# Graph layer on one core: output products split into eight parts of w, more of them run beside the scoring, the rest as plain f32 products

**Profile.** One profiled execution on the slowest core, in us unless ns is written; L12 is line 12 of the kernel. 1 busy time (PEld: TensorE's weight loads), 2 busy tenths in 40 slices (PEclk: granted clock), 3 DMA queues, 4 the chain that ended last, 5 costly groups with the idle time before them and its releaser, 6 DMA issues.

```text
span 3223.5 us, 29318 instructions
## 1 busy us (share of the span) xinstructions
PE 2688.0 (83%) x10690; PEld 1829.5 (57%) x10690; DVE 2604.7 (81%) x1425; ACT 1493.3 (46%) x1494; POOL 1169.8 (36%) x577
## 2 busy tenths in 40 slices
PE   1345678999999998888899999999999958767775
PEld 1222233344777776555577777667777636655664
DVE  7988888777989997999988788888888837656664
ACT  1210000002777775444566666666666545444552
POOL 0000000000000000000166666455555688888887
PEclk8677899999999999999999999999999989888887
DMA  9999999898999883000044444333433478787773
GB/s 362 357 358 371 373 371 362 341 342 313 356 344 348 333 318 132 0 0 1 29 150 152 154 153 148 129 124 138 140 137 140 163 272 323 283 296 265 291 292 123
DMA packets 150030, 748.45 MB, mean 232 GB/s; under 512 B 16529, under 2 KB 49554, under 8 KB 65938
## 3 DMA queue, kind: packets, MB, share of 16 engines
q1 hardware_dynamic: 131906, 722.65, 59.8%
q0 software_dynamic: 8192, 16.79, 1.7%
q10 hardware_dynamic: 9808, 7.34, 0.7%
HBM read 725.75 MB, written 20.97 MB: 232 GB/s over the span
## 4 chain that ended last, share of the span: by engine, by line
PE 45%; DVE 21%; POOL 17%; DMA 10%; issue 5%; ACT 1%; SPq 0%; DVEq 0%; POOLq 0%; ACTq 0%
POOL gat L586 14%; DMA ring<-at_blocks 9%; PE psum L1107 7%; DVE i_all L1022 6%; PE psum L1196 6%; DVE v_all L1015 5%; PE psum L1197 5%; PE psum L1200 5%; PE psum L1231 4%; PE psum L1232 3%; PE psum L1240 3%; DVE acc L875 3%; DVE ring_lo L906 3%; PE psum L1147 3%; PE psum L1203 3%
## 5 line engine op out<-in xcount | busy, mean ns | idle before, releaser
L577 POOL TENSOR_TENSOR ring_lo<-ring,a_hi 128x1024 fp32r<-128x1024 f32 x256 | 617.0, 2433 | 755.7 <-ACT a_hi L748 755.7
L769 ACT ACTIVATE row<-psum,nsq_col 128x1536 f32<-128x1536 f32 (+1 forms) x384 | 534.7, 1398 | 520.6 <-PE psum L1203 443.0
L1015 DVE MAX8 v_all<-row 128x8 f32<-128x8192 f32 x64 | 556.0, 8688 | 183.3 <-ACT row L769 183.3
L875 DVE TENSOR_TENSOR acc<-acc,ring 128x2048 f32<-128x2048 f32 x224 | 513.9, 2294 | 81.0 <-DMA ring<-at_blocks 75.2
L1022 DVE FIND_INDEX8 i_all<-v_all,row 128x8 uint32<-128x8192 f32 x64 | 555.8, 8684 | 0.0
L1107 PE MATMUL psum<-ring,hw 128*128 128x512 f32 x896 | 442.2, 651 | 117.7 <-DMA ring<-at_blocks 117.5
L586 POOL DMA_INDIRECT gat<-w_table,i_all x256 | 456.0, 1781 | 75.7 <-issue 75.7
L1196 PE MATMUL psum<-z_hi 128*128 128x512 f32 x1024 | 437.8, 428 | 47.1 <-ACT row L769 45.2
L566 POOL TENSOR_TENSOR diag<-ident,deg 128x512 f32<-128x512 f32 x16 | 28.3, 1769 | 1198.6 <-PE psum L1175 1118.5
L1197 PE MATMUL psum<-z_lo,z_hi 128*128 128x512 f32 x1024 | 409.7, 400 | 0.0
L1107 PEld LDWEIGHTS psum<-ring,hw 128*128 128x128 f32 x896 | 181.4, 208 | 368.2 <-issue 277.8
(11 more groups left out here) (133 smaller groups left out, 3626.1 us busy)
## 6 DMA issues: line engine op xcount, KB each, us to landing
ring<-at_blocks SPq DMA_DIRECT2D x592, 1024.0 KB, 5.1
ring_more<-at_blocks SPq DMA_DIRECT2D x64, 1024.0 KB, 5.9
partials<-part_out SPq DMA_DIRECT2D x32, 256.0 KB, 2.0
part_in<-partials SPq DMA_DIRECT2D x32, 256.0 KB, 6.5
hw_table<-hw_out ACTq DMA_DIRECT2D x4, 1024.0 KB, 8.8
xs<-x SPq DMA_DIRECT2D x16, 256.0 KB, 6.9
gat<-w_table,i_all POOLq DMA_INDIRECT x256, 5.0
out<-outs SPq DMA_DIRECT2D x16, 256.0 KB, 6.2
```

The costliest lines, as they stand in the source:

```text
L577: nc.gpsimd.tensor_tensor(block_lo[:, here], block[:, here], high3(k, hf).bitcast(f32), ALU.subtract).then_inc(pool_lo_made, 1)
L769: nc.scalar.activation(rows[t % 2][:, start * SLAB:(start + size) * SLAB], bank(GROUP_BANKS * (n % 2), size), ACT.Identity, scale=2.0, bia ...
L875: nc.vector.tensor_tensor(acc[:, :], acc[:, :], ring[:, pos % RING, :], ALU.add).then_inc(added, 1)
L1015: nc.vector.max(v_all[:, t, :], rows[t % 2][:, :]).then_inc(max_found, 1)
```

**Starting point.**

- median of 3 runs: 3225.87 us (3219.74 to 3227.97)
- profiled execution: time, span: 3226.6 us, 3223.5 us
- busy share PE, DVE, ACT, POOL: 83%, 81%, 46%, 36%
- DVE MAX8 x64, FIND_INDEX8 x64, mean: 8.69 us, 8.68 us
- first MAX8 starts, last MAX8 starts, last FIND_INDEX8 ends: 1269.8, 2561.3, 2582.6 us
- PE granted clock, 1617 to 2065 us and 2720 to 3200 us: 1.00, 0.85 of full speed
- PE busy in these stretches: 448.0 of 448, 357.5 of 480 us
- POOL low part of half a block, mean: 2.43 us
- POOL share of the chain that ended last, from 2500 us on: 62.8% in the gathers

**Task.**

```python
def reference(x, adj, W1, b1, W2, b2):
    h = maximum(layernorm(x), 0)                       # x: 8192 x 128
    lap(A, v): d = 1/sqrt(A.sum(-1)); return d[:,None] * (A @ (d[:,None]*v))
    z  = leaky_relu(lap(adj, h) @ W1 + b1, 0.1)        # adj: 8192 x 8192 f32
    S  = exp(-sqrt(pairwise_sq_distance(z) + 1e-10) / 2)
    S  = where(rank_in_row(S) < 4, S, 0)               # the 4 nearest of each row
    return x + lap(S + adj, h) @ W2 + b2
```

**Change tried.** w is cut into 8 parts of 8 tiles, not 4 of 16. Five parts are early (160 blocks), from tile 12 on in five runs of tiles; 4 blocks, not 8, are held back to the end of the scoring. The partial sums of parts 1 to 4 are added to those of part 0 in DRAM, by DMAs with an adding write that GpSimd issues. The 96 late blocks are read from a ring of 12 blocks as plain f32 products, with no high and low parts on ScalarE, VectorE or GpSimd. The gather buffers are four, not two; x and b2 lie in them as a fifth and sixth addend, so that GpSimd's addition of b2 to x goes; ScalarE scales the gathered rows in 16 small activations for each slab, and VectorE sums the six addends by one reduction.

```diff
-PARTS = 4
+PARTS = 8
-EARLY_PARTS = 2
+EARLY_PARTS = 5
-RUNS = ((PART_TILES + 4, 41), (43, TILES))
-HELD = 8
+RUNS = ((12, 22), (22, 33), (33, 43), (43, 54), (54, TILES))
+HELD = 4
-LATE_RING = 8
-LATE_HIGHS = 8
-POOL_LOWS = EARLY_BLOCKS + HELD
+LATE_RING = 12
+GATS = 4
+ADDENDS = TOPK + 2
...
 @block.gpsimd
+            def add_part(group):
+                slab = group % SLABS
+                pool.wait_ge(part_saved, group + 1)
+                part_kept(pool, group - 2)
+                nc.gpsimd.dma_start(partials[:, slab * SLAB:(slab + 1) * SLAB], part_out[:, group % 2, :],
+                                    accum_op=ALU.add).then_inc(part_added[group % 2], 16)
-            for k in range(POOL_LOWS):
+            for k in range(EARLY_BLOCKS):
...
+                group, i = divmod(k - 3, PART_QUADS)
+                if i == PART_QUADS - 1 and group >= SLABS:
+                    add_part(group)
+            for group in range((EARLY_BLOCKS - 3) // PART_QUADS, EARLY_GROUPS):
+                add_part(group)
...
-            pool.wait_ge(w_stored, 16 * PARTS)
+            pool.wait_ge(w_stored, 16 * (EARLY_PARTS + 2))
             for slab in range(SLABS):
-                if slab >= 2:
-                    pool.wait_ge(near_made, slab - 1)
+                if slab >= GATS:
+                    pool.wait_ge(near_made, slab - GATS + 1)
                 for c in range(QT):
                     for k in range(TOPK):
                         nc.gpsimd.indirect_dma_start(
-                            gat[slab % 2][:, c, k, :], None, w_table[:, :],
+                            gat[slab % GATS][:, c, k, :], None, w_table[:, :],
...
-                pool.wait_ge(xs_loaded[slab % 2], 16 * (slab // 2 + 1))
-                nc.gpsimd.tensor_tensor(xs[slab % 2][:, :, :], xs[slab % 2][:, :, :],
-                                        b2all[:, :].unsqueeze(1).to_broadcast([P, QT, D]), ALU.add).then_inc(xs_made, 1)
...
 @block.scalar
+            for slab in range(SLABS):
+                g = gat[slab % GATS]
+                act.wait_ge(gathered[slab % GATS], 16 * GATHERS * (slab // GATS + 1))
...
+                for c in range(QT):
+                    for k in range(TOPK):
+                        ins = nc.scalar.activation(g[:, c, k, :], g[:, c, k, :], ACT.Copy,
+                                                   scale=kern[:, slab * QT + c, k:k + 1])
+                ins.then_inc(near_scaled, 1)
...
 @block.vector
-            for k in range(POOL_LOWS, READS3):
-                low_parts3(k)
-                for stage in range(4):
-                    if k - 7 - stage in final3:
-                        output(final3.index(k - 7 - stage), stage)
+            add_early(0)
             for slab in range(SLABS):
+                if slab + 1 < SLABS:
+                    add_early(slab + 1)
+                sum_near(slab)
+                output(slab)
...
 @block.tensor
+            def product_late(k):
+                slab, q = blocks3[k]
+                first, last = q == late_quads[0], q == late_quads[-1]
+                pe.wait_ge(w_made, EARLY_PARTS + (1 if q < QUADS - PART_QUADS else 2))
+                if first and slab < 4:
+                    pe.wait_ge(score_saved, TILES * NCHUNKS)
+                elif first:
+                    pe.wait_ge(oT_made, slab - 3)
+                arrived3(pe, k)
+                for c in range(QT):
+                    ins = nc.tensor.matmul(bank(slab % 4), w_late[:, q * QT + c - EARLY_TILES, :],
+                                           block3(k)[:, c * SLAB:(c + 1) * SLAB], start=first and c == 0,
+                                           stop=last and c == QT - 1)
+                ins.then_inc(late_done, 1)
```

More of the change, by code:

```diff
@@ L91, in build @@
     READS2 = len(blocks2)
-    assert READS1 % RING == 0 and READS2 % RING == 0 and PART_QUADS == RING == QT
+    assert READS1 % RING == 0 and READS2 % RING == 0
     late_quads = range(EARLY_PARTS * PART_QUADS, QUADS)
+    LATE_PER_SLAB = len(late_quads)
     blocks3 = [(slab, part * PART_QUADS + i) for part in range(EARLY_PARTS) for slab in range(SLABS)
                for i in range(PART_QUADS)]
-    blocks3 += [(slab, q) for half in (late_quads[:PART_QUADS], late_quads[PART_QUADS:]) for slab in range(2)
+    blocks3 += [(slab, q) for half in (late_quads[:-PART_QUADS], late_quads[-PART_QUADS:]) for slab in range(2)
                 for q in half]
@@ L147, in build @@
         z_hi = at(r1, "z_hi", [P, N], f32r)
-        ring_more = at(r1, "ring_more", [P, LATE_RING - RING, BLOCK])
-        ring_more_lo = at(r1, "ring_more_lo", [P, LATE_RING - RING, BLOCK], f32r)
+        ring_more = [at(r1, "ring_more0", [P, RING, BLOCK])]
         r2 = room(4 * N)
@@ L158, in build @@
         z_lo = at(r2, "z_lo", [P, N], f32r)
-        a_hi_late = at(r2, "a_hi_late", [P, LATE_HIGHS, HALF], f32r)
+        ring_more.append(at(r2, "ring_more1", [P, RING, BLOCK]))
         r3 = room(4 * N)
@@ L163, in build @@
         row0 = at(r3, "row0", [P, N])
-        w_late = [at(r3 + 16384 * i, f"w_late{i}", [P, PART_TILES, D]) for i in range(2)]
-        w_late_lo = [at(r3 + 16384 * i, f"w_late_lo{i}", [P, PART_TILES, D], f32r) for i in range(2)]
-        w_late_hi = [at(r3 + 16384 * i + 8192, f"w_late_hi{i}", [P, PART_TILES, D], f32r) for i in range(2)]
+        w_late = at(r3, "w_late", [P, TILES - EARLY_TILES, D])
+        oT = [at(r3 + 12288 + 2048 * i, f"oT{i}", [P, SLAB]) for i in range(2)]
+        GAT_BYTES = 4 * QT * ADDENDS * D
+        outs = [at(r3 + 16384 + GAT_BYTES + 2048 * i, f"outs{i}", [P, QT, D]) for i in range(2)]
         r4 = room(4 * N)
@@ L169, in build @@
         row1 = at(r4, "row1", [P, N])
[L170 to L174, removed]
+        part_in = [at(r4 + 2 * GAT_BYTES + 2048 * i, f"part_in{i}", [P, SLAB]) for i in range(GATS)]
         rows = [row0, row1]
@@ L178, in build @@
         ring_lo = at(r5, "ring_lo", [P, RING, BLOCK], f32r)
-        a_hi = sb("a_hi", [P, HIGHS, HALF], f32r)
+        r6 = room(4 * HIGHS * HALF)
+        a_hi = at(r6, "a_hi", [P, HIGHS, HALF], f32r)
+        gat = [at(offset, f"gat{i}", [P, QT, ADDENDS, D])
+               for i, offset in enumerate((r4, r4 + GAT_BYTES, r3 + 16384, r6))]
         nsq = sb("nsq", [P, SLABS // QT * SLAB], bf16)
@@ L190, in build @@
         sq_mid = at(r7 + 15360, "sq_mid", [P, SLAB], bf16)
[L191 to L194, removed]
+        w_part = [at(r7 + 8192 * i, f"w_part{i}", [P, PART_TILES, D]) for i in range(2)]
+        w_part_lo = [at(r7 + 8192 * i, f"w_part_lo{i}", [P, PART_TILES, D], f32r) for i in range(2)]
+        w_part_hi = [at(r7 + 8192 * i + 4096, f"w_part_hi{i}", [P, PART_TILES, D], f32r) for i in range(2)]
+        near = at(r7, "near", [P, QT, D])
         v_all = sb("v_all", [P, TILES, 8])
@@ L258, in build @@
         hw2_stored = sem("hw2_stored")
-        hw2_loaded = sem("hw2_loaded")
+        hw2_loaded = [sem(f"hw2_loaded{i}") for i in range(2)]
+        hw2_late_loaded = sem("hw2_late_loaded")
         folded = sem("folded")
@@ L370, in group_of, with part_kept, late @@
             return k // PART_QUADS
-        def lows_before(k):
-            return (READS2 + k - POOL_LOWS) * HALVES
+        def part_kept(eng, group):
+            if group < SLABS:
+                eng.wait_ge(part_stored[group % 2], 16 * (group // 2 + 1))
+            else:
+                eng.wait_ge(part_added[group % 2], 16 * ((group - SLABS) // 2 + 1))
+        def late(k):
+            return k - EARLY_BLOCKS
         def part_slice(part):
@@ L448, in load3 @@
                     sp.wait_ge(halves, (READS2 - RING + k + 1) * HALVES + HALF_CREDIT)
[L449 to L452, removed]
+                elif k < EARLY_BLOCKS:
+                    sp.wait_ge(halves, products3(k - RING))
+                elif late(k) < LATE_RING - RING:
                     sp.wait_ge(score_ps, TILES * NCHUNKS)
[L454 to L456 removed]
+                elif late(k) < LATE_RING:
+                    sp.wait_ge(halves, products3(EARLY_BLOCKS - RING + slot))
+                else:
+                    sp.wait_ge(late_done, late(k) - LATE_RING + 1)
+                sp.dma_start(block3(k), at_blocks[slab, q, :, :]).then_inc(block_loaded[slot], 16)
             def load_hw2(part):
[L459 to L463, removed]
+                sp.dma_start(w_part[part % 2][:, :, :], hw2_tiles[:, part_slice(part), :]).then_inc(hw2_loaded[part % 2], 16)
             def store_part(group):
[L466 removed]
                 sp.wait_ge(part_saved, group + 1)
[L468 to L469 removed]
+                sp.dma_start(partials[:, group * SLAB:(group + 1) * SLAB],
+                             part_out[:, group % 2, :]).then_inc(part_stored[group % 2], 16)
             for k in range(RING):
@@ L475, in _ @@
             load_hw2(0)
-            store_w(0)
+            load_hw2(1)
             for k in range(RING, EARLY_BLOCKS):
[L478 to L481, removed]
                 load3(k)
[L483 to L489, removed]
```

(119 more changed lines are left out.)

175 lines of the change are left out of this document (50 added, 125 removed).

**Estimate beforehand.** The prediction took PE to bound the scoring from tile 20 on, then GpSimd's gathers the end. Its terms, 6 - 17 - 25 + 12 + 4 = -20 us, gave 3204 us, 8 times in 10 between 3165 and 3250.

**Outcome.** Run time went down by 5.6%.

| | before | after |
|---|---|---|
| median | 3224.07 us (3219.74 to 3227.97, 4 runs) | 3042.34 us (3036.76 to 3046.24, 4 runs) |
| ratio | | 0.9435, 95% interval 0.9415 to 0.9455 |
| span of the profiled execution | 3223.5 us | 3034.7 us |

The account below looks back on a forecast made before the run.

Parts of the forecast that it names:

- Scoring longer, +68 us by PE's time: Scoring, bound by PE from tile 20 on and by VectorE's searches in tiles without blocks: 1309 us before, 1377 after.
- -25 us for VectorE's traffic: Late gathers: less VectorE traffic beside them saves about 25 us, called the least certain term.
- +12 us for long gathers that come earlier: Late gathers: the long ones may begin earlier because GpSimd's adding DMAs came before, costing 12 us.
- Addition of b2 away, -17 us: Late gathers: GpSimd no longer adds b2, 1.3 us a slab, saving 17 us.
- First gather 18 us behind the last search: Between scoring and gathers: held blocks, last degrees, scaling and storing w take about 18 us; gathers start near 2668, 6 later.
- Tail +4 us: End of the kernel: ScalarE's scalings and the longer reduction lengthen the tail by 4 us.
- Late f32 blocks on PE at 3.7 us, under the gathers' pace, pay nothing directly: Late products: plain f32 blocks take PE about 3.7 us, 22 us for a slab's six, under the gathers' pace.
- The way to the other side, a low clock on PE with plain blocks of 6.8 us: Late stretch: low PE clock makes six plain blocks cost 41 us, not 22, giving about 3290 us; slower had chance 0.22.

**Why the prediction was wrong in size, and what the gain was.**

The forecast was 3204 us, 20 us less than before; measured were 3042 us, 182 us less, outside the range of 3165 to 3250. The direction was right. The main cause of the measured gain: the change took VectorE's two-operand low-part subtractions (234 of 1.2 us) out of the stretch in which GpSimd issues 256 gathers, and these subtractions had held the gathers back. From the first gather to the last it took 550.0 us before and 320.4 after, 1.25 us a gather, which is what GpSimd needs when nothing stands in its way. Of these 229.6 us, GpSimd's own addition of b2 is 17.5 (measured by putting it back: 337.9 us), and 212 are VectorE's hold on GpSimd: the 256 gathers took 456.0 us in all before and 243.6 after. 13 gathers of 12 us make 143 of the 212, shorter delays the rest. With the late products alone made plain f32 in the kernel before, so that only the subtractions (and the high parts on ScalarE) went and VectorE's other work on the gathered rows stayed, the gathers took 252.9 us: 203 of the 212 go with that step.

Step by step:

- **Scoring longer, +68 us by PE's time: held in number, in part by luck.** Measured from the first MAX8 to the end of the last search: 1384.6 us against 1312.8, +71.8. Up to the start of the last MAX8 it was +60.8. The other 11 us are a step that the prediction did not have: VectorE's scaling of w ahead of its last search took 15.06 us and not 3.45, held up by GpSimd's low parts.
- **Gathers' rate, -25 us for VectorE's traffic and +12 us for long gathers that come earlier: this step failed.** The prediction set gathers of 1.97 us beside VectorE's output chain, but kept the 12 us gathers, one a slab, as a cost of GpSimd's own that the change would only bring forward. Neither term came: no gather of the changed kernel was over 1.08 us, and the two terms together, -13 us, measured -212. The two timelines of the kernel before, side by side, show why: each 12 us gather starts 0.3 us after ten low parts on VectorE begin and ends 0.8 us after they end. One of them ran from 2803.05 to 2815.01 us, beside low parts from 2802.76 to 2814.19. Three experiments show it. With the late products plain and nothing else changed, no gather took over 2.67 us, and the time was 3102.8 us. With one 0.28 us reduction behind each block's two low parts, in the kernel before, the gathers took 440.8 us instead of 550.0 and the kernel 3124.6 us instead of 3227.1. And with ten subtractions a slab put into the changed kernel it took 3130.2 us and its gathers 390.9, with ten reductions of the same length 3058.9 and 320.5.
- **Addition of b2 away, -17 us: held** (17.5).
- **First gather 18 us behind the last search: failed, it was 49.6.** The degrees and the scaling of w were done 6 us after the last search; the store of w's last 512 KB then took 43.2 us to land, because a ring of 12 blocks of 1 MB was being loaded at 400 GB/s through another queue at the same time. With the loads from the seventh late block on held until w is stored, the store landed in 3.6 us.
- **Tail +4 us: held** (4.8).
- **Late f32 blocks on PE at 3.7 us, under the gathers' pace, pay nothing directly: the cost held, the pace did not.** They took 3.75 us with the transposes between. With gathers at 20.1 us a slab and not 36.7, PE's 22.5 us a slab is the slower of the two. The last late product still started at 2999.5 us, 18.5 us before the last gather, but only because the products had begun 58.2 us ahead of the first gather. That is why holding the loads back, worth 40 us at the first gather, was worth 17 us by stretches; by the medians it is 9 us, which the intervals of the two kernels do not tell from none.
- **The way to the other side, a low clock on PE with plain blocks of 6.8 us:** did not come. It rested on PE being idle a third of the late stretch, where the kernel before had it idle 26% (busy 357.5 of 480 us); after the change the granted clock was 0.98 of full speed from 2700 to 2900 us and 0.89 to the end, with PE busy 198 of 200 and 101 of 134 us.

By stretches the forecast was +68 - 61 - 30 + 4 = -19 us (scoring, start of the gathers, gathers, tail), the measurement +71.8 - 29.5 - 229.6 + 4.8, and -6.4 ahead of the scoring: -188.9 us of span. The miss is 170 us: 200 us in the gathers, less 31 us by which the late first gather took some of it back.

Two pages of the Trainium skill bear on this. GPSIMD Engine Reference, section Key points, says that GpSimd shares its SBUF interfaces with VectorE, with contention against VectorE instructions that have two SBUF inputs (or run in a mode that uses two ports); and Trainium Architecture — The Big Picture, section What this means for kernel authors, calls it an exclusive lock and not a split of bandwidth. The runs agree on the form: beside back-to-back two-operand subtractions a gather took 1.97 or 12 us, beside one-operand reductions 0.95. It goes in the other direction too: a VectorE multiplication of 2.28 us took 15.06 beside GpSimd's low parts and ended 2.2 us after the last of them. How long the one that waits is kept out differs. A gather came through at every second of ten subtractions in the changed kernel and at none of ten low parts in the kernel before; and the same multiplication, also beside GpSimd's low parts, took only 3.45 us in the kernel before.

What stays open is why a run of ten low parts in the kernel before let no gather through for 12 us, while ten subtractions of the same size and rate in the changed kernel let one through every 2.27 us. Waits on own results, two different operand tiles, and writing in place were each tried and made no difference (3122 to 3130 us). Nor is it how the two meet: in the changed kernel a gather that started 0.26 us after such a run began took 1.79 us. What was not tried is the work beside it: during a 12 us gather ScalarE was busy 7.3 of 11 us and PE 10.8, during a run of extra subtractions 1.1 and 6.2.

**What to carry to other kernels.**

Where GpSimd sets the end with indirect DMAs, look at what VectorE does at the start and end of every unusually long one before calling it a fixed cost: two-operand VectorE work far from the critical path can set GpSimd's pace, and its price is not in VectorE's busy time. If such work must stay, break long runs of it with a short one-operand operation (that alone gave 102 us in the kernel before), or do it in a one-operand form or on ScalarE. GpSimd's work can hold VectorE up in the same way. And when a late store releases the critical chain, look at how many megabytes of loads are already queued beside it; hold those back until it lands.

**What was not expected of the hardware.**

- A GpSimd indirect DMA takes 0.95 us plus 0.30 us of issue alone, 1.97 us beside ten extra two-operand VectorE subtractions, and 11.97 us when a run of ten low parts begins just before it. Beside low parts in pairs with 0.2 us of idle time between it took 1.00 to 1.11 us.
- 120 VectorE reductions of 0.28 us, added to a kernel and used for nothing, made it 102 us faster.
- A VectorE multiplication of 128x2048 f32 took 2.28 us alone, and 3.45 and 15.06 us beside GpSimd's subtractions.
- A 512 KB store of 512-byte rows took 43.2 us to land with up to 12 MB of block loads under way in another queue, and 3.6 us without. The Trainium skill, DMA: Bandwidth & Descriptors, section Queues, rings and completion order, says that each DMA engine takes turns between its queues packet by packet; no run here separates that from other causes.
- A reduction of 128x3072 f32 that reads with a stride took 5.4 us, 1.77 ns for each element read, where the reductions and subtractions of 128x1024 took 1.2 us, 1.2 ns an element.
